# Second norm's subtraction and scaling on ScalarE, last norm on GpSimd, transposes evacuated in another order

### What is the reference?

```python
h = layernorm(x, ln1_w, ln1_b)
h = bitlinear(h, w1, b1)              # 1024 -> 4096
h = gelu(h)
h = layernorm(h, ln2_w, ln2_b)        # over 4096: (h - mu) * rsqrt(var + eps) * w + b
out = bitlinear(h, w2, b2)            # 4096 -> 1024
x = _layernorm(x + out)               # no weights
```

### Which lines change?

ScalarE subtracts the mean and scales in the second norm (`norm`, one Identity activation per 1024 columns with a per-row scale and bias); VectorE makes that bias in one small product. VectorE then multiplies by the weights and adds the bias in two halves of 2048 and takes the maximum over all 4096 at once. ScalarE's list has the evacuations `t2(0)` and `t2(1)` ahead of the third gelu, `t2(2)` ahead of the last square, and the four `norm` between `t2(3)` and `t2(7)`. The two first transposes of tile t+2 stand together behind `f2(t, 6)`. The last norm's subtraction and scaling is made by GpSimd, which first negates the mean.

```diff
 # GpSimd
+            def final(t):
+                k = n_rs
+                e.wait_ge(sem["ve_dve"], k + 1)
+                if t > 0:
+                    e.wait_ge(sem["ob_pool"], t)
+                e.tensor_scalar(col(NEG), col(MV + 2 * (k % 4)), -1.0, None, ALU.mult).then_inc(sem["pself"], 1)
+                power()
+                e.wait_ge(sem["pself"], t + 1)
+                e.wait_ge(sem["rs_pool"], k + 1)
+                e.tensor_scalar(xr[t % 3][:, :], xr[t % 3][:, :], col(NEG), col(RS + k % 8), ALU.add,
+                                ALU.mult).then_inc(sem["ob_pool"], 1)
...
             for t in range(NTIL):
                 if t > 0:
-                    power()
+                    final(t - 1)
                 if t + 2 < NTIL:
                     power()
                 if t + 1 < NTIL:
                     power()
                     with_b2(t + 1)
-            power()
+            final(NTIL - 1)
...
 # TensorE
             def f2(t, k):
-                e.wait_ge(sem["te_act"], N_T2[t] + (k if k < 7 or t + 2 >= NTIL else 7) + 1)
+                e.wait_ge(sem["te_act"], N_T2[t] + k + 1)
...
                     if k < 6:
                         t2(t, k + 2)
-                    elif t + 2 < NTIL:
-                        t1(t + 2, k - 6)
+                    elif k == 6 and t + 2 < NTIL:
+                        t1(t + 2, 0)
+                        t1(t + 2, 1)
...
 # ScalarE (the square is now a function of its own, square(t, i))
+            def norm(t, i):
+                k = rs_of(t)
+                if i == 0:
+                    e.wait_ge(sem["ng_dve"], t + 1)
+                seg = gt[t % 2][:, i * 1024:(i + 1) * 1024]
+                e.wait_ge(sem["sq_act"], 4 * t + 4)
+                e.activation(seg, seg, AF.Identity, bias=col(NM + t % 2), scale=col(RS + k % 8)).then_inc(sem["nr_act"], 1)
...
             for t in range(NTIL):
-                if t + 1 < NTIL:
-                    for i in range(3):
+                more = t + 1 < NTIL
+                if more:
+                    for i in range(2):
                         gelu(t + 1, i)
+                        square(t + 1, i)
+                if t == 0:
+                    for i in range(4):
+                        norm(0, i)
                 t2(t, 0)
                 t2(t, 1)
-                if t + 1 < NTIL:
+                if more:
+                    gelu(t + 1, 2)
+                    square(t + 1, 2)
                     gelu(t + 1, 3)
-                for k in range(8):
-                    if k < 6:
-                        t2(t, k + 2)
-                    elif t + 2 < NTIL:
-                        t1(t + 2, k - 6)
+                t2(t, 2)
+                if more:
+                    square(t + 1, 3)
+                for k in range(3, 8):
+                    t2(t, k)
+                    if more and k < 7:
+                        norm(t + 1, k - 3)
+                if t + 2 < NTIL:
+                    t1(t + 2, 0)
+                    t1(t + 2, 1)
...
 # VectorE, second(t)
+                e.wait_ge(sem["rs_pool"], k + 1)
+                e.tensor_tensor(col(NM + b), col(G1 + 3), col(RS + k % 8), ALU.mult).then_inc(sem["ng_dve"], 1)
+                yield
...
-                e.wait_ge(sem["rs_pool"], k + 1)
-                for i in range(4):
-                    seg = gt[b][:, i * 1024:(i + 1) * 1024]
-                    mine(e.tensor_scalar(seg, seg, col(G1 + 2), col(RS + k % 8), ALU.subtract, ALU.mult))
+                for i in range(2):
+                    seg = gt[b][:, i * 2048:(i + 1) * 2048]
+                    e.wait_ge(sem["nr_act"], 4 * t + 2 * i + 2)
+                    mine(e.tensor_tensor(seg, seg, ln2w[:, i * 2048:(i + 1) * 2048], ALU.mult))
                     ready()
-                    mine(e.tensor_tensor(seg, seg, ln2w[:, i * 1024:(i + 1) * 1024], ALU.mult))
+                    mine(e.tensor_tensor(seg, seg, ln2b[:, i * 2048:(i + 1) * 2048], ALU.add))
                     yield
-                    ready()
-                    mine(e.tensor_tensor(seg, seg, ln2b[:, i * 1024:(i + 1) * 1024], ALU.add))
-                    ready()
-                    mine(e.tensor_reduce(col(G1 + 5 + i), seg, AX.X, ALU.max, apply_absolute_value=True))
-                    yield
-                ready()
-                mine(e.tensor_reduce(col(G1 + 9), col(G1 + 5, 4), AX.X, ALU.max))
+                ready()
+                mine(e.tensor_reduce(col(G1 + 9), gt[b][:, :], AX.X, ALU.max, apply_absolute_value=True))
+                yield
...
 # VectorE, final(t, kept)
                 spread((r[:, 0:512], r[:, 512:1024]), kept)
-                yield
-                k = kept[-1]
-                e.wait_ge(sem["rs_pool"], k + 1)
-                e.tensor_scalar(r[:, :], r[:, :], col(MV + 2 * (k % 4)), col(RS + k % 8), ALU.subtract,
-                                ALU.mult).then_inc(sem["ob_dve"], 1)
                 yield
```

More of the change, by code:

```diff
@@ L148, with rs_of @@
 N_T2 = [4 + 10 * t if t < NTIL - 1 else 4 + 10 * (NTIL - 2) + 8 for t in range(NTIL)]
+def rs_of(t):
+    return NTIL + 3 if t == 0 else NTIL + 1 + 3 * t if t < NTIL - 1 else 4 * NTIL - 3
 class Bump:
@@ L262, in build_program @@
     BST, A1M, A1S, VE, RS, A1D, MV = 18, 30, 31, 32, 40, 48, 50
-    GS, GQ, G1, G2 = 64, 72, 80, 92
+    GS, GQ, G1, G2, NEG, NM = 64, 72, 80, 92, 94, 95
     def x1_ap(t, c0=0, c1=E):
@@ L280, in build_program @@
         "one_pool s_pe e_act m_dve m_pool av_pe nm_dve fl_pe fe_dve bg_dve dself xb_pool ve_dve rs_pool x1_dve "
-        "q1_dve t_pe te_act f1_pe b1_dve g_act sq_act q2_dve f2_pe fo_dve ob_dve x2_pool pself").split()
+        "q1_dve t_pe te_act f1_pe b1_dve g_act sq_act q2_dve ng_dve nr_act f2_pe fo_dve ob_pool x2_pool pself").split()
     with contextlib.ExitStack() as stk:
@@ L338, in _ @@
             for t in range(NTIL):
-                e.wait_ge(sem["ob_dve"], t + 1)
+                e.wait_ge(sem["ob_pool"], t + 1)
                 e.dma_start(out_d[t * 128:(t + 1) * 128, :], xr[t % 3][:, :]).then_inc(sem[f"d_out{t % 3}"], 16)
@@ L687, in gelu, with square @@
                              accum_out=col(GS + gc)).then_inc(sem["g_act"], 1)
-                e.wait_ge(sem["g_act"], n + 1)
+            def square(t, i):
+                gc = (t % 2) * 4 + i
+                seg = gt[t % 2][:, i * 1024:(i + 1) * 1024]
+                e.wait_ge(sem["g_act"], 4 * t + i + 1)
                 e.activation(sqt[:, :], seg, AF.Square, bias=0.0, scale=1.0,
                              accum_out=col(GQ + gc)).then_inc(sem["sq_act"], 1)
+            def norm(t, i):
+                k = rs_of(t)
+                if i == 0:
+                    e.wait_ge(sem["ng_dve"], t + 1)
+                seg = gt[t % 2][:, i * 1024:(i + 1) * 1024]
+                e.wait_ge(sem["sq_act"], 4 * t + 4)
+                e.activation(seg, seg, AF.Identity, bias=col(NM + t % 2), scale=col(RS + k % 8)).then_inc(sem["nr_act"], 1)
             for t in range(2):
@@ L697, in _ @@
                         gelu(0, i)
+                        square(0, i)
             for t in range(NTIL):
-                if t + 1 < NTIL:
-                    for i in range(3):
+                more = t + 1 < NTIL
+                if more:
+                    for i in range(2):
                         gelu(t + 1, i)
+                        square(t + 1, i)
+                if t == 0:
+                    for i in range(4):
+                        norm(0, i)
                 t2(t, 0)
                 t2(t, 1)
-                if t + 1 < NTIL:
+                if more:
+                    gelu(t + 1, 2)
+                    square(t + 1, 2)
                     gelu(t + 1, 3)
-                for k in range(8):
-                    if k < 6:
-                        t2(t, k + 2)
-                    elif t + 2 < NTIL:
-                        t1(t + 2, k - 6)
+                t2(t, 2)
[8 more added lines that the diff above has]
+                    t1(t + 2, 1)
         @blk.vector
```

### What does the profiler show before the change?

How to read it: one execution, slowest core, us unless ns; L and a number is a source line. 1 busy time by engine, 2 the same in 40 slices (tenths; PEclk the granted TensorE clock), 3 DMA queues, 4 the chain that set the end, 5 groups by cost and what they waited for, 6 DMA issues and landing times.

```text
span 1509.4 us, 30329 instructions; the slowest of 8 cores (1496.8 to 1509.4 us)
## 1 busy us (share of the span) xinstructions
PE 1271.6 (84%) x9988; PEld 638.1 (42%) x9988; DVE 915.8 (61%) x1429; ACT 785.6 (52%) x1058; POOL 255.0 (17%) x351
## 2 busy tenths in 40 slices
PE   4899999999999979898388748498888888898896
PEld 1444555455544545455143313244444444344442
DVE  1322266575565645466044445788888888888874
ACT  0245678687787868688154503244334444444341
POOL 3111111312212122221123320011111111111100
PEclk9999999999999999899598878799999999999998
DMA  9901057566453434444911260000000000000000
GB/s 147 172 19 29 15 154 238 156 212 182 126 152 91 144 91 131 139 140 151 269 43 57 82 140 2 1 15 15 15 15 15 15 15 29 15 15 15 15 15 29
DMA packets 45936, 125.27 MB, mean 83 GB/s; under 512 B 4704, under 2 KB 21088, under 8 KB 44128
## 3 DMA queue, kind: packets, MB, share of 16 engines
q1 hardware_dynamic: 34272, 101.84, 21.7%
q0 software_dynamic: 11376, 19.40, 8.5%
q10 hardware_dynamic: 144, 2.10, 0.5%
HBM read 125.94 MB, written 16.78 MB: 95 GB/s over the span
## 4 chain that ended last, share of the span: by engine, by line
PE 56%; DVE 15%; ACT 10%; issue 8%; DMA 7%; POOL 3%; DVEq 0%; ACTq 0%; POOLq 0%; SPq 0%
PE psA L619 14%; PE pf L469 10%; PE psS L521 8%; PE pf L479 8%; ACT ptb L659 7%; PE psA L542 6%; PE psS L602 6%; DVE hp L882 4%; DMA xr<-xq 3%; DMA wo_s<-wo 3%; DVE q L929 2%; PE pf L504 2%; PE pf L584 1%; DMA wv_s<-wv 1%; ACT gt L686 1%
## 5 line engine op out<-in xcount | busy, mean ns | idle before, releaser
L659 ACT ACTIVATE ptb<-psS 128x1024 bf16<-128x1024 f32 (+7 forms) x640 | 546.7, 876 | 271.8 <-PE psS L521 256.6
L619 PE MATMUL psA<-w2s,q2T 128*128 128x512 fp8e4 x1024 | 252.5, 391 | 47.1 <-ACT q2T L671 47.1
L542 PEld LDWEIGHTS psA<-vv,ptb 128*128 128x128 bf16 x4352 | 215.7, 99 | 175.8 <-issue 68.7
L542 PE MATMUL psA<-vv,ptb 128*128 128x65 bf16 x4352 | 242.6, 195 | 33.3 <-DVE ptb L825 16.7
L469 PE MATMUL pf<-xT,wkq_s 128*128 128x512 bf16 x768 | 240.4, 394 | 34.0 <-DMA xT<-xt 16.9
L602 PE MATMUL psS<-w1s,q1T 128*128 128x512 fp8e4 x1024 | 231.7, 385 | 15.9 <-ACT q1T L671 15.9
L521 PE MATMUL psS<-qT,kT 64*128 64x512 bf16 (+7 forms) x1280 | 230.1, 355 | 13.5 <-ACT ptb L659 10.0
L372 POOL TENSOR_TENSOR ptb<-ptb,dmaskb 128x128 bf16<-128x128 bf16 x224 | 127.8, 574 | 564.1 <-ACT ptb L659 561.3
L686 ACT ACTIVATE gt<-hp 128x1024 bf16<-128x1024 f32 x64 | 67.7, 1058 | 188.7 <-DVE hp L882 188.6
L619 PEld LDWEIGHTS psA<-w2s,q2T 128*128 128x128 bf16 x1024 | 96.7, 100 | 152.3 <-issue 65.7
L602 PEld LDWEIGHTS psS<-w1s,q1T 128*128 128x128 bf16 x1024 | 99.8, 99 | 136.3 <-issue 25.9
(11 more groups left out here) (84 smaller groups left out, 1022.2 us busy)
## 6 DMA issues: line engine op xcount, KB each, us to landing
stage<-w1t SPq DMA_DIRECT2D x64, 512.0 KB, 4.7
stage<-w2t SPq DMA_DIRECT2D x64, 512.0 KB, 4.9
xT<-xt POOLq DMA_DIRECT2D x8, 1024.0 KB, 40.0
wspill<-tern SPq DMA_DIRECT2D x64, 128.0 KB, 2.0
xr<-xq SPq DMA_DIRECT2D x16, 512.0 KB, 3.8
out<-xr SPq DMA_DIRECT2D x16, 512.0 KB, 2.6
wkq_s<-wkq POOLq DMA_DIRECT2D x8, 512.0 KB, 6.7
w1s<-wspill SPq DMA_DIRECT2D x4, 1024.0 KB, 16.3
```

Source lines behind the costliest of these rows:

```text
L542: i = e.matmul(psA[:, h * 512 + c * 65:h * 512 + (c + 1) * 65], ptb[:, po:po + 128], vv[:, vo + 65 * h:vo + 65 * (h + 1)], start=(kb == 0 ...
L619: r = e.matmul(psA[:, nn * 512:(nn + 1) * 512], q2T[:, cc * 128:(cc + 1) * 128], w2s[:, cc * E + nn * 512:cc * E + (nn + 1) * 512], start= ...
L659: e.activation(bass.AP(ptb, (g % 3) * 1024 + noff(g), [[3 * 1024, 128], [512, 2], [1, w]]), bass.AP(psS[g % 2], noff(g), [[1024, 128], [51 ...
```

### How long did it take before?

| From the profiled execution, slowest of 8 cores | |
|---|---|
| its own time; span | 1511.17 us; 1509.4 us |
| PE busy (TensorE products) | 1271.6 us, 84% of the span |
| DVE busy (VectorE) | 915.8 us, 61% |
| ACT busy (ScalarE) | 785.6 us, 52% |
| POOL busy (GpSimd) | 255.0 us, 17% |
| second product, L619 | 252.5 us busy, 47.1 us idle before it, ended by ACT q2T L671 |
| gelu, L686 | 67.7 us busy, 188.7 us idle before it, 188.6 ended by DVE hp L882 |

### What was expected?

The prediction took VectorE's in-order chain as the bound: 5.0 us removed per tile, less added waits for ScalarE, net 2.0 us over 15 tiles, 30 us, with 2 to 3 us given back at the end; 1482 us, range 1464 to 1502.

### Faster or slower?

The kernel needs nearly the same time, 0.44% less.

| | before | after |
|---|---|---|
| time, median | 1508.65 us | 1501.42 us |
| ratio, 95% interval | | 0.9956 [0.9945, 0.9967] |
| profiled execution: its own time; span | 1511.17 us; 1509.4 us | 1502.3 us; 1500.8 us |
| from one `output` to the next, mean of 13 tiles | 35.34 us | 35.12 us |
| VectorE busy in such a tile | 30.07 us | 26.37 us |

A forecast was written before the change was run, and what follows sets the result against it.

The forecast's parts named there:

- the 2.0 us forecast: Net gain per tile: 5.0 us removed from VectorE's chain, less the added waits for ScalarE; 30 us over 15 tiles.
- 3.0 us of waiting for ScalarE: Before the second norm's first half, VectorE waits 2.7 us for two passes and an evacuation, about 0.3 us for product and signal.
- the 4.2 us forecast for both: VectorE work removed per tile: subtractions with scaling 2.16 us, last norm 0.81 us, eight merged instructions 1.2 us including gaps.
- the removal of the last norm: Taking the last norm off VectorE saves 0.81 us of work and its 0.80 us wait for GpSimd's reply per tile.
- the second half would be nearly ready in time: In the second norm, VectorE should find the second half nearly ready; no separate wait was sized for it.
- the removed subtractions: Four subtractions with scaling leave VectorE in each tile, 4 x 0.540 = 2.16 us.
- VectorE's chain set the tile: In the feed-forward stage VectorE, working in order, is the bound: busy 230.46 of 270 us.
- evacuating ahead of gelu: Evacuating transposes earlier on ScalarE starts the second product some 3 us sooner per tile; alone, almost nothing gained.
- The merged instructions: Merging halves and reductions removes eight VectorE instructions per tile, estimated at 0.15 us each, 1.2 us in all.
- the way in which it makes the kernel slower: GpSimd's last norm takes 5 us or more, delaying the next first norm's reply by 3 us or more: about 1525 us.
- the first norm's reply: GpSimd's later reply for the next first norm costs VectorE about as much as before.
- the negation and GpSimd's norm: At the kernel's end, GpSimd's slower last norm (2.1 against 0.81 us) and its negation give back 2 to 3 us.

### Why was the prediction wrong?

**The main cause.** The work taken from VectorE came back as waits for ScalarE. In each tile VectorE lost 3.7 us of work, its idle time grew by 3.5 us, and only 0.2 us of the 2.0 us forecast was left. Two waits are new: 4.3 us for the second norm's passes and 1.8 us for the last square. With the one wait taken out alone, by moving the fourth sums back ahead of the first norm's bias and maximum, the kernel took 1472.7 us instead of 1501.4; with the other taken out alone, by giving the subtraction and scaling back to VectorE, 1467.4 us; with both, 1436.1 us. The gains, 29 and 34 us alone and 65 us together, add up as nearly as they can be told (the 34 us are known to some 10 us), so the two waits are separate. The forecast itself had 3.0 us of waiting for ScalarE; the measured 6.1 us are 3.1 us more, and 1.3 us came back elsewhere (a reply of GpSimd, 0.8 us; and 3.7 us of work with 1.0 us of short gaps went, 0.5 us more than the 4.2 us forecast for both): that is the missing 1.8 us a tile.

**The step that failed: a list whose order was taken as fixed.** The sum counted the removal of the last norm as 0.81 us of work and one reply of 0.80 us and left the rest of VectorE's list where it was. But that piece filled a place between the sums. Without it the first norm's bias and maximum moved ahead of the fourth sums (the bias of the first product's last block), those sums came 2 us later, and ScalarE's gelu, evacuation and square behind them had only some 1.1 us of VectorE's work left to run beside. The forecast had no term for this, and it costs 1.8 us in every tile. With the order mended, the run's 1472.7 us lies 9 us below the 1482 forecast. That the changed kernel's 1501.4 us still lies inside the stated range (1464 to 1502, at its very end), and that less than 2% either way had the largest chance, 0.51, is luck: the range was not drawn with this wait in mind.

**The term that was mis-sized: the wait for ScalarE.** The forecast had 2.7 us for two passes and an evacuation, 0.3 us for the small product and the signal, and said that the second half would be nearly ready in time. The first half's wait was 3.10 us, so this part was nearly right, though a pass took 1.23 us and not the square's 1.06. What was mis-sized is the second half: VectorE waited for it another 0.67 to 2.34 us, 1.2 us on average, because ScalarE evacuates between passes there too: 4.3 us in all. The Trainium skill, on the page ScalarE: Activation LUTs, in the section "What ACT_TABLE_LOAD costs", says that each per-partition pointer operand of an activation adds about 93 ns; the pass has two, the square none, and the measured difference, 1233 against 1054 ns, agrees: 179 ns, where twice 93 ns would be 186.

**What it was traded for.** The forecast valued the removed subtractions at four times 0.540 us. In halves of 2048 VectorE does the same in 2 x 0.81 = 1.62 us, which is less than the first half's wait alone. Moving this part to ScalarE is a loss in this loop: 36.6 us, from 1436.1 us with the subtraction on VectorE to 1472.7 us with it on ScalarE, both with the fourth sums back in their old place.

**What held.** The forecast had VectorE's chain set the tile and expected almost nothing of evacuating ahead of gelu by itself: with the new order of evacuations alone the kernel before took 1509.5 us, ratio 0.9993 [0.9982, 1.0005]. The merged instructions saved about what was forecast: the maxima 0.46 us (4 x 1.22 against 4.42), the products and additions 0.63 us (8 x 0.692 against 4 x 1.226), and the small last maximum 0.16 us, without the gaps between them. GpSimd's last norm took 1.19 us, so the way in which it makes the kernel slower (5 us or more) did not come about; the first norm's reply, forecast to cost as before, cost nothing any more, 0.80 us better. The same shift of the list did that: the third sums now stand between the first norm's variance and its scaling, and VectorE works through them while GpSimd answers. At the end the negation and GpSimd's norm cost 0.7 us (from the last `output` to the end of the norm 5.58 us against 4.85), not 2 to 3.

**What was missed beyond that.** "Almost nothing alone" does not mean worthless. With both waits out, going back to the old order of evacuations took the kernel from 1436.1 to 1487.9 us. There VectorE's list was short enough for TensorE to matter, and with the old order VectorE waited 3.7 us a tile for the first product.

### What carries over to other kernels?

When a piece leaves an in-order list, read what slides up into its place, and ask which other engine's chain starts behind the instructions that slide back. Work handed to another engine is worth its own duration only if the giver has something to do until the answer comes; else set the round trip against the work, here 4.3 us of waiting against 1.62 us. Parts of a change should be timed with the others mended too: the same reordering was worth nothing before and 52 us where the engine that bound the loop had been relieved.

### What did the runs show of the hardware?

TensorE lost more than its waits. After an idle time of 3.48 us in the changed kernel eight products took 3.50 us, where they otherwise take 1.89: nearly twice the time, as fits a fall from 2.4 to 1.2 GHz, the clock's two levels. From 1190 to 1460 us the granted clock was 0.94 (0.98 before). Not every such wait was followed by slow products:

```profile
1001.85 1.89 PE L638 MATMUL psA<-w2s,q2T 128*128 128x512 fp8e4 x8 [3.36 <-ACT q2T L691]
```

With the fourth sums moved back, when the same wait was 1.46 us, the eight products took 1.89 us and the granted clock was 1.00 from 1000 to 1400 us.

The low clock seems to have cost time in some tiles of the changed kernel: three of the 13 took 35.9 to 36.3 us where ten took 34.5 to 35.4, and in just these three VectorE's wait for the second half was 2.1 to 2.3 us, in the others 0.7 to 1.1. The first of the three:

```profile
1186.14 1.23 DVE L958 TENSOR_TENSOR gt<-gt,ln2w_s 128x2048 bf16<-128x2048 bf16 x1 [2.19 <-ACT gt L723]
```

With the fourth sums moved back and the clock at 1.00 it was 0.67 us in every tile. That the clock is the reason was not tested by itself.

A bfloat16 subtraction with scaling on VectorE took 540 ns for 1024 columns and 810 ns for 2048, so on a straight line through the two, half of the shorter one's time does not grow with the columns.
